# First layer in one block, its projections spread over the steps; earlier weights and first rows in two head layers

**Trace summary.** How to read it: one execution, slowest core, us unless ns; L and a number is a source line. 1 busy time by engine, 2 the same in 40 slices (tenths; PEclk the granted TensorE clock), 3 DMA queues, 4 the chain that set the end, 5 groups by cost and what they waited for, 6 DMA issues and landing times. The chain is left out here.

```text
span 2782.4 us, 52841 instructions
## 1 busy us (share of the span) xinstructions
PE 2514.1 (90%) x20724; PEld 1505.2 (54%) x20724; DVE 1809.0 (65%) x3335; ACT 1538.6 (55%) x2923; POOL 1254.9 (45%) x1640
## 2 busy tenths in 40 slices
PE   5777699999999999899799779998978999999998
PEld 3565377777777777666566523333532222236776
DVE  8784476776776766678378456665457888853333
ACT  3454366666666666566466446565224677664443
POOL 4573366766666666465055046664162333320000
PEclk9987699999999999999999979999987999999999
DMA  4000200100100110031011031010014000000000
GB/s 149 32 2 3 69 23 23 24 23 19 28 23 19 24 27 17 8 83 40 6 36 40 6 123 35 31 35 5 1 40 139 23 26 26 26 1 1 5 4 8
DMA packets 54298, 87.29 MB, mean 31 GB/s; under 512 B 18106, under 2 KB 24250, under 8 KB 52899
## 3 DMA queue, kind: packets, MB, share of 16 engines
q1 hardware_dynamic: 54052, 83.91, 10.4%
HBM read 46.32 MB, written 7.34 MB: 19 GB/s over the span
## 5 line engine op out<-in xcount | busy, mean ns | idle before, releaser
L1240 POOL TENSOR_TENSOR l_probs<-l_probs,l_row_inv 128x1024 f32<-128x1024 f32 x256 | 481.6, 1901 | 289.8 <-DVE l_row_inv L1351 289.8
L2462 DVE TENSOR_REDUCE l_lowest<-bank 128x1 f32<-128x1024 f32 (+7 forms) x512 | 486.9, 984 | 155.0 <-PE bank L2374 81.3
L2537 ACT ACTIVATE l_probs_T<-bank 128x512 f32<-128x512 f32 (+3 forms) x896 | 439.7, 555 | 267.5 <-PE bank L2392 264.1
L1363 DVE CUSTOM_DVE_ANT_0 l_probs<-bank,l_neg_bias 128x1024 f32<-128x1024 f32 x256 | 303.3, 1222 | 200.7 <-PE bank L1270 200.5
L1434 ACT COPY l_probsT<-bank 128x512 f32<-128x512 f32 x256 | 149.9, 586 | 298.0 <-PE bank L1287 298.0
L1424 ACT ACTIVATE l_probs<-l_probs,l_neg_max 128x1024 f32<-128x1024 f32 x256 | 292.6, 1146 | 13.1 <-DVE l_neg_max L1363 9.5
L2371 PE MATMUL bank<-l_k_rows,l_q_rows 72*128 72x512 bf16 (+2 forms) x896 | 270.2, 374 | 27.1 <-DMA l_q_rows<-l_parts_q 21.1
L2392 PE MATMUL bank<-l_q_rows,l_k_rows 120*128 120x512 bf16 (+3 forms) x896 | 261.0, 360 | 21.6 <-POOL l_q_rows L2297 18.7
L1287 PEld LDWEIGHTS bank<-ident,l_probs 128*128 128x128 f32 x2048 | 220.3, 141 | 102.3 <-POOL l_probs L1240 87.9
L1270 PE MATMUL bank<-l_k,l_q 64*128 64x512 f32 x1024 | 259.4, 626 | 10.4 <-DVEq L48 6.0
L2409 PE MATMUL bank<-l_probs_T,l_v_pair 128*32 128x512 f32 (+3 forms) x1792 | 251.3, 561 | 11.3 <-issue 4.3
(11 more groups left out here) (363 smaller groups left out, 4115.4 us busy)
## 6 DMA issues: line engine op xcount, KB each, us to landing
l_rot_across<-l_rot SPq DMA_DIRECT2D x256, 64.0 KB, 2.0
l_k_rows<-l_parts_k SPq DMA_DIRECT2D x64, 144.0 KB
l_q_rows<-l_parts_q SPq DMA_DIRECT2D x192, 48.0 KB
f1l_v_skewed<-f1l_v SPq DMA_DIRECT2D x64, 130.0 KB, 2.3
f_coef<-in_L_up_weights SPq DMA_DIRECT2D x3, 1536.0 KB, 12.5
f_coef<-in_L_down_weights SPq DMA_DIRECT2D x9, 512.0 KB, 3.9
f_w<-in_L_w SPq DMA_DIRECT2D x2, 2304.0 KB, 16.4
l_parts_q<-l_parts SPq DMA_DIRECT2D x4, 768.0 KB, 4.2
```

What stands on the lines that cost most here:

```text
L1240: nc.gpsimd.tensor_tensor(p, p, rinv[:, u:u + 1].broadcast_to([P, L]), ALU.mult).then_inc(p_full.sem, 1)
L1363: nc.vector.tensor_tensor_reduce(probs[:, n % RING, j, :], slots[j][:, :], nbias[:, odd, j, c0:c0 + L], 1.0, HUGE, ALU.add, ALU.min, nmax[ ...
L2462: v_.tensor_reduce(low[:, j, 0, qt:qt + 1], s_slot[place["scores", p, n] % 2][:, 0:seen(qt)], AX.X, ALU.min).then_inc(s_free, 1)
L2537: nc.scalar.activation(pT[:, slot_of(t - 1, n), c0:c1], ring[bank][:, c0 - half * 512:512], ACT.Exp, scale=-1.0).then_inc(e_full, 1)
```

**Starting point.**

| | before |
|---|---|
| median of 3 runs | 2777.63 us (2776.35 to 2777.76) |
| profiled execution: its own time | 2784.16 us |
| profiled execution: span | 2782.4 us |
| PE busy | 2514.1 us (90%) |
| DVE busy | 1809.0 us (65%) |
| ACT busy | 1538.6 us (55%) |
| POOL busy | 1254.9 us (45%) |
| mean granted TensorE clock | 0.951 |

**Reference program.**

```python
# layer 0, attention: 16 heads of 8, segments of 64; each segment also sees
# every fourth token of the segments at -2, -1, +1, +2
q, k, v = x @ Wq + bq, x @ Wk + bk, x @ Wv + bv
out = softmax(q @ k.T / sqrt(8)) @ v                  # own segment
for off in (-2, -1, 1, 2):                            # where that segment exists
    out += softmax(q @ kd[seg + off].T / sqrt(8)) @ vd[seg + off] / 4
x = layernorm(x + out @ Wo + bo)
# layer 0, feed-forward: up and down are butterflies of 9 stages over 512 features
h = gelu(butterfly(x @ W_exp + b_exp, up_weights) + up_bias)
x = layernorm(x + butterfly(h, down_weights) @ W_con + b_con + down_bias)
# layers 2 and 3, attention (layer 2 causal, with a bias in the denominator)
q, k, v = x @ Wq.T, x @ Wk.T, x @ Wv.T
x = layernorm(x + softmax(q @ k.T / sqrt(8)) @ v @ Wo.T + bo)
```

**Modification.** Layer 0: the loading block is merged into the attention block. `x` is loaded in four pieces and turned in four banks; the biases and weights of Q and K are loaded straight after the first two pieces. The distances are made by two additions to the positions. The projections of one group are put at other steps, some ahead of the step's output matmul (`early`) and some behind it (`later`), with separate banks for some of the first ones. The bias row's 18 parts on DVE are cut up: 4 before step 0, 2 after each of steps 0 to 3, and 6 after the last. The last group's normalisation is moved into the feed-forward block, whose biases are now loaded in the attention block, and the transpose of its first normalised group stands behind `fall(2)`.

Layers 2 and 3: the q, k and v weights have a buffer of their own, which the block of the layer before loads; the rows of the first pair of heads are stored on their own and loaded before the other rows are stored.

```diff
+    def load_heads(self, sp, inputs):
+        sp.dma_start(self.w_heads[:, :], self.dram[inputs]).then_inc(self.w_heads_loaded, 16)
+        self.w_heads_loads += 1
...
+    def load_bias(self, sp, d):
+        sp.dma_start(self.up_bias, d["L0_up_bias"]).then_inc(self.bias_loaded, 16)
+        for i in range(2):
+            sp.dma_start(self.bias_y[:, i, :], d["L0_y_bias"][i, :].partition_broadcast(P)).then_inc(self.bias_loaded, 16)
...
-            load_x(k, tables, loads)
-            l0_attention(k, w, mats, tables)
-        l0_ffn(k, mats)
+            l0_attention(k, w, mats, tables, norm)
+        l0_ffn(k, mats, norm)
...
-    jobs_at = {m: [] for m in range(-1, STEPS + 1)}
-    jobs_at[-1] = [(kind, 0) for kind in ("K0", "K1", "Q")]
-    jobs_at[0], jobs_at[1], jobs_at[2] = [("V0", 0)], [("V1", 0), ("K0", 1)], [("K1", 1), ("Q", 1)]
-    jobs_at[3] = [("V0", 1), ("V1", 1)]
+    early, later = ({m: [] for m in range(-1, STEPS + 1)} for _ in range(2))
+    early[-1] = [("Q", 0), ("K0", 0), ("K1", 0)]
+    later[0] = [("V0", 0), ("V1", 0)]
+    later[1] = [("K0", 1), ("K1", 1), ("Q", 1)]
+    early[3] = [("V0", 1)]
+    for tg in range(1, NG):
+        if tg < NG - 1:
+            early[R * tg], later[R * tg] = [("Q", tg + 1)], [("K1", tg + 1)]
+            early[R * tg + 1] = [("K0", tg + 1)]
+            early[R * tg + 3] = [("V0", tg + 1)]
+        later[R * tg + 1] = [("V1", tg)]
     for tg in range(NG):
-        if 1 <= tg < NG - 1:
-            jobs_at[R * tg] += [("K0", tg + 1), ("K1", tg + 1)]
-            jobs_at[R * tg + 1] += [("Q", tg + 1)]
-            jobs_at[R * tg + 2] += [("V0", tg + 1)]
-            jobs_at[R * tg + 3] += [("V1", tg + 1)]
-        jobs_at[R * tg + R + LAG].append(("Y", tg))
+        later[R * tg + R + LAG].append(("Y", tg))
...
+    row_parts = {-1: range(0, 4), U: range(2 * mats.ROW_STAGES, mats.PARTS)}
+    for m in range(4):
+        row_parts[m] = range(4 + 2 * m, 6 + 2 * m)
...
+            load_x(0)
+            load_x(1)
+            w.load(sp)
+            tables.load(sp)
+            w.load_values(sp)
+            load_x(2)
+            load_x(3)
+            mats.load_row(sp, k.dram)
+            w.load_out(sp)
+            mats.load_up(sp, k.dram)
+            tables.load_weights(sp)
+            mats.load_bias(sp, k.dram)
             mats.join_row(sp)
...
-            norm.tensor(pe, NG - 1)
...
-            dve.wait_ge(w.loaded, 16 * 6)
-            for n in row_parts[-1]:
-                mats.row_ready(dve, n)
-                mats.row_part(v_, row, n)
+            tables.angles(dve)
+            bias_row(-1)
+            dve.wait_ge(w.v_loaded, 32)
...
-                if m == 0:
-                    for n in row_parts[0]:
-                        mats.row_ready(dve, n)
-                        mats.row_part(v_, row, n)
+                bias_row(m)
+                if m == U:
                     row.wait()
-                if m == U:
...
             rise(1)
+            pe.wait_ge(bias_ready, 1)
+            first.tensor(pe, NG - 1)
             fall(0)
             rise(2)
             fall(1)
-            pe.wait_ge(bias_ready, 1)
-            norm.tensor(pe, 0)
+            pe.wait_ge(first.xT_ready, NG)
             rise(3)
             fall(2)
+            norm.tensor(pe, 0)
+            pe.wait_ge(down_ready, 1)
+            fall(3)
             norm.tensor(pe, 1)
-            fall(3)
...
-                store(0)
+                store(0, 0, 2 * D, moved_first)
+                sp.wait_ge(moved_first, 16 * (1 + PARTS))
+                load(0)
+                store(0, 2 * D, P, moved[0])
+                store(1, 0, P, moved[1])
                 sp.wait_ge(moved[0], 16 * (1 + PARTS))
-                load(0)
-                store(1)
                 load(1)
...
-                pe.wait_ge(loaded, 16)
+                pe.wait_ge(k.w_heads_loaded, 16 * k.w_heads_loads)
```

More of the change, by code:

```diff
@@ L140, in __init__ @@
         self.rstd = self.sb("ln_rstd", [P, 2, 3, GROUP])
+        self.w_heads = self.sb("w_heads", [P, 3 * C])
+        self.w_heads_loaded = self.sem("w_heads_loaded", ctx)
+        self.w_heads_loads = 0
         self.ps = [ctx.enter_context(nc.psum_tensor(f"bank{i}", [P, width], F32))
@@ L323, in __init__ @@
         self.own, self.own_row = k.sem("f0_mats_own", ctx), k.sem("f0_row_own", ctx)
+        self.bias_y, self.up_bias = k.res[:, 0, 0:2 * C].rearrange("p (i c) -> p i c", c=C), k.res[:, 1, 0:L0_HID // P]
+        self.bias_loaded = k.sem("f0_bias_loaded", ctx)
     def load_up(self, sp, d):
@@ L416, in __init__, with load_values, load_out @@
         self.loaded, self.out_loaded = k.sem("l0_w_loaded", ctx), k.sem("l0_wo_loaded", ctx)
+        self.v_loaded = k.sem("l0_wv_loaded", ctx)
     def load(self, sp):
         d = self.d
-        for out, src in ((self.wk, d["L0_attn_Wk"]), (self.wq, d["L0_attn_Wq"]), (self.wv, d["L0_attn_Wv"]),
-                         (self.bqk, d["L0_bqk"]), (self.row_mask, d["L0_row_mask"]),
-                         (self.bv, d["L0_bv"].partition_broadcast(P))):
+        for out, src in ((self.bqk, d["L0_bqk"]), (self.row_mask, d["L0_row_mask"]), (self.wq, d["L0_attn_Wq"]),
+                         (self.wk, d["L0_attn_Wk"])):
             sp.dma_start(out[:, :], src).then_inc(self.loaded, 16)
+    def load_values(self, sp):
+        d = self.d
+        sp.dma_start(self.wv[:, :], d["L0_attn_Wv"]).then_inc(self.v_loaded, 16)
+        sp.dma_start(self.bv[:, :], d["L0_bv"].partition_broadcast(P)).then_inc(self.v_loaded, 16)
+    def load_out(self, sp):
+        d = self.d
         sp.dma_start(self.bo[:, 0, :], d["L0_bo"].partition_broadcast(P)).then_inc(self.out_loaded, 16)
@@ L432, in l0, with l0_attention @@
         mats = Butterflies(k, ctx)
+        norm = TokenNorm(k, ctx, "l0n")
         with ExitStack() as c2:
             w = L0Weights(k, c2)
[L436 to L440, removed]
-            load_x(k, tables, loads)
-            l0_attention(k, w, mats, tables)
-        l0_ffn(k, mats)
-def l0_attention(k, w, mats, tables):
+            l0_attention(k, w, mats, tables, norm)
+        l0_ffn(k, mats, norm)
+def l0_attention(k, w, mats, tables, norm):
     nc = k.nc
@@ L453, in l0_attention @@
     STEPS = U + LAG
-    jobs_at = {m: [] for m in range(-1, STEPS + 1)}
-    jobs_at[-1] = [(kind, 0) for kind in ("K0", "K1", "Q")]
-    jobs_at[0], jobs_at[1], jobs_at[2] = [("V0", 0)], [("V1", 0), ("K0", 1)], [("K1", 1), ("Q", 1)]
-    jobs_at[3] = [("V0", 1), ("V1", 1)]
-    for tg in range(NG):
-        if 1 <= tg < NG - 1:
-            jobs_at[R * tg] += [("K0", tg + 1), ("K1", tg + 1)]
-            jobs_at[R * tg + 1] += [("Q", tg + 1)]
-            jobs_at[R * tg + 2] += [("V0", tg + 1)]
-            jobs_at[R * tg + 3] += [("V1", tg + 1)]
-        jobs_at[R * tg + R + LAG].append(("Y", tg))
+    early, later = ({m: [] for m in range(-1, STEPS + 1)} for _ in range(2))
[9 more added lines that the diff above has]
+        later[R * tg + 1] = [("V1", tg)]
+    for tg in range(NG):
+        later[R * tg + R + LAG].append(("Y", tg))
+    jobs_at = {m: early[m] + later[m] for m in early}
     jobs = [job for m in range(-1, STEPS + 1) for job in jobs_at[m]]
     number = {job: n for n, job in enumerate(jobs)}
+    bank_names = {("Q", 0): "turned0", ("K1", 0): "turned1", ("V1", 0): "out", ("K1", 1): "turned1", ("Q", 1): "turned0"}
+    bank_name = lambda job: bank_names.get(job, "jobs")
+    before = {}
+    for job in jobs:
+        same = [j for j in jobs[:number[job]] if bank_name(j) == bank_name(job)]
+        before[job] = same[-1] if same else None
+    row_parts = {-1: range(0, 4), U: range(2 * mats.ROW_STAGES, mats.PARTS)}
+    for m in range(4):
+        row_parts[m] = range(4 + 2 * m, 6 + 2 * m)
     of_act = lambda job: job[0][0] in "KQ"
@@ L472, in l0_attention @@
         done_by[job] = sum(R if j[0] == "Q" else 1 for j in mine)
+    turned_free = max(done_by["K1", 1], done_by["Q", 1])
     with ExitStack() as ctx:
@@ L491, in l0_attention @@
         bq_ready, x_biased, own_norm = sem("bq_ready"), sem("x_biased"), sem("own_norm")
-        norm = TokenNorm(k, ctx, "l0n")
+        x_loaded = [sem(f"x_loaded{i}") for i in range(3)]
+        made, zeroed = sem("ident_made"), sem("xT_zeroed")
+        x_turned, x_taken = sem("x_turned"), sem("x_taken")
+        tables.work_space(ctx)
         block = ctx.enter_context(nc.Block())
         o_bank, t_bank = k.ps_out[0], k.ps_turned
-        bank_of = lambda kind, tg: t_bank[("K1", "Q").index(kind)] if tg == 0 and kind in ("K1", "Q") else k.ps_out[1]
+        banks = {"turned0": t_bank[0], "turned1": t_bank[1], "out": o_bank, "jobs": k.ps_out[1]}
+        bank_of = lambda kind, tg: banks[bank_name((kind, tg))]
+        x_bank = [k.ps_all[:, 0:512], k.ps_all[:, 512:1024], o_bank, t_bank[0]]
         scores = k.ps_all[:, :]
@@ L518, in _, with load_x @@
         def _(sp):
+            def load_x(g):
+                b, t0 = g * GROUP // TPB, g * GROUP % TPB
```

(139 more changed lines are left out.)

24 lines of the change are left out of this document (11 added, 13 removed).

**Predicted.** The prediction took layer 0's attention to be bound by a cycle of PE and DVE. Its terms, 12 + 6 - 1.5 + 9 + 8 + 11, were written as 44 us, from 2777.6 to about 2734 us, range 2718 to 2751.

**Outcome.** Run time went down by 1.8%.

The changed kernel takes 2726.78 us (median of 4 runs, 2725.35 to 2731.16), the kernel before 2777.70 us (2776.35 to 2780.51): 50.9 us less, a ratio of 0.9818 with a 95% interval of 0.9801 to 0.9835. The profiled executions took 2725.40 us and 2784.16 us, the latter 6.5 us above its median. So the two traces lie 58.8 us apart where the medians lie 50.9 apart, and they do not say in which stage the surplus sits. A single trace places a long stage to a few us only: over the eight traces of this case layer 1, whose own work is the same in all, spans 1304.7 to 1308.9 us.

What follows compares the result with a forecast made beforehand.

Steps and rivals of the forecast that it cites:

- Start: Start of layer 0's attention: with four bias-row parts ahead and weights loaded sooner, DVE starts the first step 12 us earlier.
- Early steps: Early steps of layer 0's attention: moving the bias row's six top parts from step 0 to the tail gains some 6 us.
- The rival: Layer 0's attention: row parts delay every score cycle in full, first scores read no earlier; about 2787 us; chance of slower 0.01.
- Later steps: Later steps of layer 0's attention: spreading the projections removes a third of DVE's waits for scores and values, about 9 us.
- Tail: Tail of layer 0's attention: loses about 1.5 us, as the bias row's six top parts move there from step 0.
- Feed-forward part: Layer 0's feed-forward part: overlapping the last normalisation, earlier biases and the new order save about 8 us.
- Head layers: Layers 2 and 3: shorter waits for weights and for the first rows save 5.5 us a layer, 11 for two.
- all these waits lie on the path: Whole kernel: nothing overlaps layers, so the waits removed count towards the 44 us sum.

**Why the prediction came out in its range, with terms that missed both ways.**

The measured 2726.8 us lies within the predicted 2718 to 2751, 7 us under the likeliest 2734. The terms did not hold as well as the sum. By the traces the early steps, the later steps and the feed-forward part gained some 20 us more than forecast, and the tail of the attention and the head layers 9 us less. That these misses partly cancel is luck. (The terms add to 44.5 us; 44 was written.)

The main cause of the outcome is that VectorE (DVE) no longer waits for TensorE (PE) between the 16 steps of layer 0's attention, as the projections stand at other places. These steps have 26.5 of the 58.8 us by which the two traces differ. DVE's idle time there fell from 37.3 to 6.6 us, while its work rose from 142.9 to 147.0 us. With the projections alone put back at their old steps the kernel took 2744.8 us, 18 us more than the changed kernel, and DVE was idle for 26.3 us again. With only two of them back behind the output projection Y (V0, the first value projection, of the last two groups), it took 2739.8 us, 13 us more.

- Start: about 12 us earlier was predicted for the first scores that DVE reads, 12.9 came. The reason held: DVE's work on the bias row stood ahead of scores that were ready. With the row alone put back there, the first scores were read 12.1 us later, so the earlier loads and the merged block alone gave DVE only 0.9 us (36.26 against 35.41). The whole kernel became only 5 to 7 us slower by that, as much of the row is work that moves.
- Early steps: 6 us were predicted from six parts of the row that leave step 0. This step failed: with the row put back and the projections left as changed, the 16 steps took as long (153.59 against 153.61 us). The eight parts that came into the steps filled 4.8 us of waits and otherwise cost what the six had. The first four steps took 56.1 us before and 41.0 after; 38.1 with the row put back, and 49.7 with the projections put back. So each change alone shortens them, and beside the new places of the projections the move of the row adds nothing. The rival, that the row's parts in the steps would delay every step in full, did not come either.
- Later steps: 9 us were predicted, from a third of the later waits; together with the early steps 15 were predicted and 26.5 came. This step failed in size. The 28.8 us of waits in the last 13 steps were taken for a cost of the projections' matmuls, of which spreading could save a third. They were mostly a round trip: PE stood behind one job, Y in two steps (12.9 us of DVE's waits) and V0 in a third (9.1 us), until DVE had emptied the bank of PSUM that the next job needs, and everything behind that job came late. Over the same steps 3.6 us of waits for scores and none for values are left.
- Tail: 1.5 us lost was predicted, 6.5 us was lost. The six top parts of the row were priced at 6 us from step 0 of the kernel before, where POOL (GpSimd) stood idle. Beside POOL's own work they take from 176.85 to 192.49 us, 15.6 us, and the normalisation of three groups, on which PE waits ahead of Y, starts only then. With the row put back the tail took 19.9 us instead of 25.2.
- Feed-forward part: 8 us were predicted, 16.7 came. Of the two transposes that were moved only the first was priced, and the slower matmuls behind a wait of PE were not. With both put back the kernel took 2735.7 us, 9 us more, and this part took 11.3 us more by the trace. The late bias load was read as holding the first Gelu for 6.19 us. By the traces it held it little: the first Gelu starts 3.1 us after the first rise now and 3.5 before, and what moved is the rise, which stood behind the last normalisation and starts 4.1 us sooner. No run undid that alone.
- Head layers: 11 us were predicted, 5.5 in each. Between the traces before and after it is 7.0 us, 1.4 in layer 2 and 5.7 in layer 3; with this part alone undone the trace gave 10.5 us, the medians 5.4 and the ratios 2.5. In layer 3 the term held. In layer 2 the first pair's scores start 5.5 us earlier as predicted, but the step "all these waits lie on the path" failed there: the second pair's rows now wait behind two stores instead of one, and PE waits 3.46 us for them. With that load ahead of the second store, layer 2 was 2.2 us shorter.

What stays open: the stages of the two traces add to 58.8 us and the medians differ by 50.9; and the size of layer 2's part, between nothing and 4 us.

**What to carry to other kernels.**

When two jobs on an in-order engine share a bank, the second one waits for the taker's whole queue (here 3.3 and 4.8 us), and so does everything behind it; look at what stands behind the wait, and put the second job behind the work that the taker needs next. Price such a move by the idle time of the engine that limits the steps (here 37 us), not by the moved job's own duration. Where two changes fill the same waits, do not add their gains: with either the row or the projections moved alone the first four steps became shorter, but the two together gave no more than the projections alone. When a load is made earlier, look for the next load in the same queue: it may now be the late one.

**What the runs showed of the hardware.**

Small DVE operations were slowed by POOL far beyond their size. Two multiplications of 1x512 took 1.27 us in step 0 of the kernel before, where POOL was idle, and 3.35 to 4.65 us in the tail of the changed kernel beside POOL's tensor operations. In the changed kernel two of 8x64 took 0.34 us at 49.08 us, where a POOL operation began halfway, and 2.47 us at 19.59 us, beside a POOL operation all along. POOL's operation of 128x1024 rose from 1.93 to 2.38 us in that tail. The Trainium skill, page "SBUF — State Buffer", section "Who interferes with whom", says that a DVE instruction with two inputs in SBUF contends with a GpSimd instruction that reads SBUF; the traces agree for these multiplications. The normalisation of a group (four scalings of 128x128, with one tensor as input) was slowed too: 5.61 us beside POOL in the tail of the kernel before, 1.12 us with POOL idle in that of the changed one. The rows, first of the kernel before, then of the changed one:

```profile
41.50 1.27 DVE L402 TENSOR_TENSOR f_tmp_row<-f_up_bias_row,f_row_top_coef 1x512 f32<-1x512 f32 x2
...
216.51 5.61 DVE L276 TENSOR_SCALAR x_tok<-x_tok,l0n_mean_var,l0n_rstd 128x128 f32<-128x128 f32 x4
```

```profile
182.04 4.65 DVE L363 TENSOR_TENSOR f_tmp_row<-f_up_bias_row,f_row_top_coef 1x512 f32<-1x512 f32 x2
...
192.74 1.12 DVE L229 TENSOR_SCALAR x_tok<-x_tok,l0n_mean_var,l0n_rstd 128x128 f32<-128x128 f32 x4
```

The same 32 matmuls of the last fall took 3.74 us at a granted clock of 1.00 (2.4 GHz), and 5.90 us in the kernel before, behind a wait of PE of 3.54 us, at 0.50 (1.2 GHz) for the first 3 us. In four places of these traces the matmuls behind a wait of PE of 3.5 to 3.6 us took 1.6 to 2.2 us longer than without it, so the wait cost about half as much again.
